# Two-layer transformer block with a router, fp32 by split fp32r: the weights' split and loads in another order at the start, lin2's pieces and the router's logits at other places in the turn, other orders in the first and last turns

### What is the reference?

```python
x = x + attn(layernorm(x))          # q, k, v with 16 heads of 16
#   attn: scores k.q, softmax over the queries (axis -2), sum over keys,
#         gelu (erf), / sqrt(512), @ out_w
#         x = ln(src + attn_out) * ln1_g + ln1_b
#         ff = gelu(x @ lin1) @ lin2        # 256 -> 1024 -> 256
#         returns ln(x + ff) * ln2_g + ln2_b
x = x + ffn(layernorm(x))
#   ffn:  logits = xt @ router_w (8 experts), softmax, top 2, renormalised
#         out = (gelu_tanh(xt @ w1 + b1) @ w2 + b2) * sum of the two weights
```

### What was edited?

**Start.** SyncE loads x, Wqk, two constants, Wv, Wo and the gains, each early weight with a semaphore of its own. Behind element 1's rows stand the first piece of F1 and seven small loads (`load_small`). Five late pieces that stood before turn -1 and the two that stood behind a wait there go to the end of turn -1 and into turn 0. VectorE makes the statistics first and then splits Wqk, Wv and Wo in the order of their use (`split_early`); Wr and the bias rows are split at the end of turn -1 (`split_rows`). Two sets of zeros are written by GpSimd instead of VectorE. q and k of the second half of element 0 are kept in `hs` instead of `aT`, so that ScalarE does not wait there for the first half to be written; both key loads stand ahead of the second half's writes.

**Turn 0.** `project_shift` stands at group 4 and writes to bank `BL[0]`. GpSimd's splits of late weights are cut into steps (gain, copy, two halves of the subtraction), listed by group in `LATE_STEPS`; the pieces of W2 are split at the end of turn 0 and the start of turn 1, and F1's first piece in turn -1.

**Turn 1.** On VectorE the split of the attention and the first norm stand ahead of lin2's norm. GpSimd's part of that norm moves to the end of turn 1 and, for the norm ahead of the router, to the start of turn 2.

**All turns.** Six entries of `PLACES` move: lin2's pieces 5, 6 and 7 each go to place 2 of a group whose places 0 and 1 hold projection pieces, pieces 14 and 15 move by a place, and the router's logits are made in four parts instead of two. `SPLIT_AT` has 6 for 7.

**Last turns.** In turns 32 and 33 TensorE's order is written out: the transposes first (the second one into bank PV), then lin2 with the router and two of ffn1's eight pieces between its pieces; VectorE orders its steps to it.

```diff
+        rows_raw = praw[:, 0:D]
+        shift_raw = praw[0:2, D:2 * D]
+        rows_hi = W2[:, 1, 0, :]
...
-        def qkhl(job, part):
+        def qkhl(i, job, part):
+            if isinstance(i, int) and i == -1 and job >= 2:
+                return hs[:, job - 2, part, :]
             return aT[:, part, job % 2, :]
...
+        def n_bank(i, pr):
+            return PV if isinstance(i, int) and i >= B and pr == 1 else QL
...
-            (0, 0, "F", 2), (0, 1, "F", 3), (1, 0, "Q", 2), (1, 1, "Q", 3), (0, 2, "F", 4), (3, 0, "Q", 4),
+            (0, 0, "F", 2), (0, 1, "F", 3), (0, 2, "F", 4), (1, 0, "Q", 2), (1, 1, "Q", 3), (1, 2, "F", 5),
...
-        SPLIT_AT = (0, 2, 4, 7, 9, 11)
+        SPLIT_AT = (0, 2, 4, 6, 9, 11)
...
+            def load_small():
+                sp.dma_start(early[3][0], wr.rearrange("p a b -> p (a b)")).then_inc(s_w, 16)
+                sp.dma_start(masks[:], masks_in).then_inc(s_w, 16)
+                sp.wait_ge(s_zero, 1)
+                sp.dma_start(rows_raw[0:4, :], rows).then_inc(s_w, 16)
...
+                if nxt and not cur:
+                    load_late(0)
+                    load_small()
                 if nxt:
                     keep_q(0)
                     keep_k(0)
+                if isinstance(i, int) and i == 0:
+                    load_late(4)
+                    load_late(5)
                 if cur:
                     load_k(i, 1, 0)
                     load_k(i, 1, 1)
                 if nxt:
                     load_q(0)
+                    if not cur:
+                        load_k(0, 0, 0)
+                        load_k(0, 0, 1)
                     keep_q(1)
                     keep_k(1)
...
                     load_q(1)
+                if isinstance(i, int) and i == -1:
+                    sp.wait_ge(s_wlo, 3)
+                    for n in (2, 3, 1):
+                        load_late(n)
...
-            pe.wait_ge(s_wlo, NW)
-            pe.wait_ge(s_rows, 2)
-            pe.wait_ge(s_const, 1)
-            pe.wait_ge(s_kzero, 2)
+            pe.wait_ge(s_c0, 32)
...
-                    for n in range(2 * part, 2 * part + 2):
+                    for n in range(part, part + 1):
...
+                    if gr == 4 and isinstance(i, int) and i == 0:
+                        project_shift()
...
+                if not cur and not nxt:
+                    n_transposes(0)
+                    if prv:
+                        lin2(0)
+                        lin2(1)
+                    n_transposes(1)
+                    if prv:
+                        lin2(2)
+                        lin2(3)
+                    for n in range(CH):
+                        router(n)
                 if old:
                     ffn1(0)
+                    if prv and not cur:
+                        for n in range(4, 10):
+                            lin2(n)
                     ffn1(1)
+                    if prv and not cur:
+                        for n in range(10, 16):
+                            lin2(n)
...
-                    if job == 2:
+                    if job == 2 and cur:
                         act.wait_ge(s_qscr[0], 32 * (i + 2))
...
+            def split_early(n):
+                raw, w, _src = early[n]
+                dve.tensor_copy(part_of(w, 0), raw).then_inc(s_whi, 1)
+                dve.wait_ge(s_whi, n + 1)
+                dve.tensor_tensor(part_of(w, 1), raw, part_of(w, 0).bitcast(F32), ALU.subtract).then_inc(s_wlo, 1)
...
             stats0(0, 0)
             stats0(0, 1)
+            dve.wait_ge(s_we[0], 16)
...
+            split_early(0)
+            dve.wait_ge(s_we[1], 16)
+            split_early(1)
...
-                        if kind == "R" and n == 1 and old:
+                        if kind == "R" and n == CH - 1 and old:
                             router_logits()
...
+                if isinstance(i, int) and i == 1:
+                    add_lin2(0)
+                    add_lin2(1)
+                    attention_split()
+                    add_attention(0)
+                    add_attention(1)
+                    norm1(0)
+                    norm1(1)
...
+            LATE_STEPS = ((), (), ((1, 1),), ((1, 2),), ((1, 3),), ((2, 0), (2, 1)), ((2, 2),), ((2, 3), (3, 0)),
+                          ((3, 1),), ((3, 2),), ((3, 3), (4, 1)), ((4, 2),), ((4, 3), (5, 1)), ((5, 2),), ((5, 3),), ())
```

More of the change, by code:

```diff
@@ L129, in build @@
         s_carried = sem("waits_carried")
-        s_w = sem("weights_loaded")
+        s_we = [sem(f"first_weights_loaded{n}") for n in range(3)]
+        s_c0 = sem("first_constants_loaded")
+        s_w = sem("constants_loaded")
+        s_gains = sem("gains_loaded")
         s_wl = [sem(f"late_weights_loaded{n}") for n in range(8)]
@@ L547, in project_v @@
                 def project_v(n):
+                    if n == 0 and not cur:
+                        pe.wait_ge(s_wlo, 2)
                     if n == 0 and cur:
@@ L602, in other, with project_shift @@
                         router(n)
-                if isinstance(i, int) and i == 1:
-                    pe.wait_ge(s_llo, NL)
+                def project_shift():
+                    pe.wait_ge(s_w, 16 * N_LOADS)
+                    for n in range(2):
+                        pe.wait_ge(s_wl[2 + n], 16)
+                    for k in range(FT):
+                        for kt in range(KT):
+                            mm = pe.matmul(BL[0][:, k:k + 1], (y1, x1)[kt][:].rearrange("p c d -> p (c d)")[:, k * P:(k + 1) * P],
+                                           ln1_c[:, 1, kt:kt + 1], start=(kt == 0), stop=(kt == KT - 1))
+                    mm.then_inc(s_bp, 1)
                 if cur:
@@ L704, in body @@
                         ffn2(k)
-                if isinstance(i, int) and i == -1:
-                    project_shift()
                 if cur:
@@ L1138, in body @@
                     router_weights()
+                    if prv and not cur:
+                        ffn2_lo(0)
+                        ffn2_lo(1)
                 if prv:
@@ L1141, in body @@
                     affine(2, m, 1, z, 1, s_ga)
+                    if not cur:
+                        ffn2_hi(2)
+                        ffn2_lo(2)
                     scale2(0)
                     scale2(1)
-                if old:
+                    if not cur:
+                        ffn2_hi(3)
+                        ffn2_lo(3)
+                if old and (cur or not prv):
                     ffn2_lo(0)
@@ L1169, in body @@
                     norm1(1)
-                if has_after(i):
+                if cur and has_after(i):
                     stats0(i + 2, 0)
@@ L1341, in body @@
                     shift_v(1)
-                if prv:
+                if prv and not (isinstance(i, int) and i == 1):
                     for pr in range(2):
                         ln_rstd(2, m, pr)
-                    for pr in range(2):
-                        ln_rstd(3, m, pr)
-                        for c in range(2 * pr, 2 * pr + 2):
-                            norm(3, m, xr[:, c, :], z[:, c, :], c)
+                    norms3(m)
                 if cur:
@@ L1358, in body @@
                                        ALU.add).then_inc(s_acopy, 1)
+                if nxt and not cur:
+                    split_whole(0)
                 if has_after(i):
@@ L1366, in body @@
                     shift_v(1)
+                if isinstance(i, int) and i == 1:
+                    for pr in range(2):
+                        ln_rstd(2, m, pr)
             turns(pool, body)
```

234 lines of the change are left out of this document (139 added, 95 removed), and 4 rows, old and new, of the table PLACES.

### What did one profiled run look like?

One profiled execution on the slowest core, in us unless ns is written; L12 is line 12 of the kernel. 1 busy time (PEld: TensorE's weight loads), 2 busy tenths in 40 slices (PEclk: granted clock), 3 DMA queues, 4 the chain that ended last, 5 costly groups with the idle time before them and its releaser, 6 DMA issues.

```text
span 3198.1 us, 69824 instructions
## 1 busy us (share of the span) xinstructions
PE 3091.7 (97%) x19616; PEld 2320.6 (73%) x19616; DVE 2377.8 (74%) x4979; ACT 2285.0 (71%) x5442; POOL 2005.7 (63%) x2619
## 2 busy tenths in 40 slices
PE   5889999999999999999999999999999999999998
PEld 3557777777777777677777777777777777777777
DVE  4668777778777778777778777778777778777763
ACT  3667877667877667877667877667877767877663
POOL 4766666666666666666666666666666666666653
PEclk8889999999999999999999999999999999999999
DMA  6333433233333233433233433233433233432200
GB/s 190 80 89 93 106 86 82 78 82 92 105 85 79 81 83 92 105 85 75 81 86 92 105 85 76 77 89 92 105 85 74 81 88 92 105 85 65 68 21 21
DMA packets 171255, 275.20 MB, mean 86 GB/s; under 512 B 13878, under 2 KB 63164, under 8 KB 171196
## 3 DMA queue, kind: packets, MB, share of 16 engines
q1 hardware_dynamic: 171196, 274.48, 32.9%
HBM read 173.76 MB, written 100.66 MB: 86 GB/s over the span
## 4 chain that ended last, share of the span: by engine, by line
PE 79%; ACT 6%; issue 5%; DVE 2%; POOL 0%; ACTq 0%; DVEq 0%; POOLq 0%
PE bl L478 18%; PE score L467 17%; PE pv L529 14%; PE score L513 12%; ACT E L798 6%; PE ql L467 5%; PE ql L457 4%; PE pv L467 3%; PE ql L587 2%; DVE negmax L978 2%; PE pv L457 1%; PE ql L449 1%; PE bl L449 1%; PE bl L442 1%; ACT aT L761 1%
## 5 line engine op out<-in xcount | busy, mean ns | idle before, releaser
L978 DVE TENSOR_REDUCE negmax<-score 128x1 f32<-128x512 f32 x2048 | 1294.0, 683 | 286.9 <-PE score L513 283.3
L798 ACT ACTIVATE E<-score,negmax 128x512 f32<-128x512 f32 x2048 | 1388.7, 689 | 131.7 <-DVE negmax L978 76.0
L513 PE MATMUL score<-qst,kst 128*128 128x512 f32 x2048 | 744.9, 423 | 35.7 <-ACT E L798 32.1
L1286 POOL TENSOR_TENSOR rZ<-Z,minus_c 128x4 f32<-128x4 f32 x480 | 485.5, 1011 | 353.4 <-ACT E L798 347.3
L513 PEld LDWEIGHTS score<-qst,kst 128*128 128x128 f32 x2048 | 357.9, 189 | 328.2 <-ACT E L798 246.3
L529 PE MATMUL pv<-E,vpad 128*32 128x512 f32 x4096 | 502.9, 608 | 5.5 <-DVE vpad L987 2.9
L478 PEld LDWEIGHTS bl<-W,hs 128*128 128x128 f32 x3072 | 435.0, 189 | 40.9 <-POOL hs L1267 6.1
L478 PE MATMUL bl<-W,hs 128*128 128x256 f32 x3072 | 449.9, 282 | 5.1 <-POOL hs L1267 5.1
L798 ACT ACTIVATION_READ_ACCUMULATOR E<-score,negmax 128x1 f32 x2048 | 417.2, 204 | 0.0
L467 PE MATMUL score<-xT,F 128*128 128x512 f32 x1536 | 373.5, 399 | 0.0
L467 PEld LDWEIGHTS score<-xT,F 128*128 128x128 f32 x1536 | 285.3, 189 | 90.0 <-issue 25.2
(11 more groups left out here) (140 smaller groups left out, 4608.9 us busy)
## 6 DMA issues: line engine op xcount, KB each, us to landing
qst<-q_scratch SPq DMA_DIRECT2D x256, 256.0 KB, 6.1
kst<-k_scratch SPq DMA_DIRECT2D x256, 256.0 KB, 4.1
k_scratch<-aT SPq DMA_DIRECT2D x192, 256.0 KB
q_scratch<-aT SPq DMA_DIRECT2D x128, 256.0 KB
xin<-in_x SPq DMA_DIRECT2D x32, 512.0 KB, 3.5
xr<-in_x SPq DMA_DIRECT2D x32, 512.0 KB, 3.6
out<-x SPq DMA_DIRECT2D x64, 256.0 KB, 2.2
g<-in_f SPq DMA_DIRECT2D x4, 512.0 KB, 6.8
```

What stands on the lines that cost most here:

```text
L513: pe.matmul(SB[j][:], kst[:, par, j, sc * P:(sc + 1) * P], qst[:, 4 * half + j, :], start=True, stop=True).then_inc(s_score, 1)
L798: act.activation(E[:, t % ES, :], SB[t % 4][:], ACT.Exp, bias=negmax[:, t:t + 1], accum_out=Z[:, t // 4, t % 4:t % 4 + 1]).then_inc(s_exp, 1)
L978: dve.tensor_reduce(negmax[:, t:t + 1], SB[t % 4][:], AX.X, ALU.max, negate=True).then_inc(s_max, 1)
L1286: pool.tensor_tensor(rZ[:, gr % 2, :], Z[:, gr, :], minus_c[:], ALU.pow).then_inc(s_rz, 1)
```

### What were the times without the change?

| what | us |
|---|---|
| median of 3 runs | 3198.7 |
| lowest and highest run | 3196.9, 3200.87 |
| the profiled execution, and its span | 3200.05, 3198.1 |
| first score | 56.08 |
| one turn in the loop (maximum to maximum) | 95.81 |

### Faster or slower?

Run time went down by 0.8%.

The changed kernel takes 3172.83 us in the median of 4 runs (3171.16 to 3176.36), the kernel before 3198.76 beside it (3196.9 to 3200.87): a ratio of 0.992, 95% interval 0.9908 to 0.9933, 25.9 us less. The profiled execution took 3171.16 us with a span of 3169.4.

What follows compares the result with a forecast made beforehand. TensorE bounds the middle turns (busy 95.05 of 95.81 us), with waits at the edges. Terms -17.4 + 1.0 - 6.1 - 9 - 5.5 = -37.0 gave 3162 us, range 3136 to 3178 (forecast case's own range 3150 to 3170).

Steps and rivals of the forecast that it cites:

- rival (1): Start: late-weight and scratch loads meet in one queue, or middle turns give 0; 4 to 12 us or 9; 3174, chance 0.22.
- signs of being wrong: Turn 0 growing over 5 us, `project_shift` waiting for W1, first router quarter waiting for `nT`, middle turn staying at 95.8.
- Norm before split: Start: statistics ahead of the weight split bring the first projection earlier, less 2.0 us lost by GpSimd; -10.4 us.
- Rival (3): Start: GpSimd's norm scalings wait until VectorE's weight split ends, 4 us more than taken; 3166, chance 0.07.
- Keys before the second half: Start: key loads ahead of the second half's writes, no ScalarE wait for scratch writes; first score 7 us earlier.
- Turn 0: Turn 0: uncovered `project_shift` costs 3.5 us, GpSimd's splits in steps save 2.5; together +1.0 us.
- Turn 1: Turn 1: attention split ahead of lin2's norm cuts TensorE's wait for `aT` from 9.75 to 3.68; -6.1 us.
- The middle turns: Moved lin2 pieces are hidden at their new places: -0.3 us a turn, -9 over 30 turns.
- the ring: Middle turns: the chain score, maximum, exp, score limits the pairs, not TensorE's own 5.95 us of work.
- Router in quarters: All turns: the same 16 router matmuls in four parts, one behind the last score; zero change.
- The last two turns: Turns 32 and 33: interleaving -2.5, second transpose in another bank -2, ffn1 waits halved -1; sum -5.5 us.
- Rivals (2) and (4): (2) middle-turn pairs fall to TensorE's 5.95: 3122, chance 0.11; (4) first router quarter waits for `nT`: 3222, chance 0.04.

Runs made afterwards that it cites:

- keys_behind: Changed kernel with the first key loads behind the second half's writes again, `hs` kept: 3174.89 us (one run).
- shift_two_w2: Changed kernel with `project_shift` in eight pieces over groups 4 to 7, F2's first half ahead of W1, W2's first-half split moved to turn 1: 3172.36 us.
- router_halves: Changed kernel with the router in halves at the old places, lin2's other pieces at the new ones: 3174.16 us.

### Why was the prediction right, and where it was not?

Forecast 3162, measured 3172.8: faster and inside the range, but 11 us off, outside the own range of the forecast's case (3150 to 3170) and 1 us from rival (1)'s 3174, which had a chance of 0.22. Part of that rival came: the middle turns gave almost nothing, W1 landed after `project_shift` wanted it (0.74 us), and GpSimd stood still on a split (4.49 us in turn 0). Its keys at the old 10.2 us did not come: from their first issue to the first score it is 7.6. Of the signs of being wrong two came, that wait for W1 and a middle turn that did not fall below 95.8 (95.98). Between 3163.0, the forecast for the profiled execution, and its 3171.16 us lie 8.2: 2.5 in turn 0, 1.4 in turn 1, 4.6 in turns 2 to 30, the rest below 0.5 each way. By its steps:

*Norm before split*: -10.4 summed, -11.06 measured, from two errors that cancel, which was luck. GpSimd loses 2.6 us where 2.0 were taken; the table load of 1.28 us, which left the way, was in no term. Rival (3), the norm blocked through the split, did not come: 2.6, not 6.

*Keys before the second half*: -7.0 summed, -6.2 measured (23.3 us from projection to first score, after 29.5), and the reason was the one given: the bytes ahead in the queue (`keys_behind`). First score: -17.24 for -17.4.

*Turn 0*: +1.0 summed, +3.48 measured. Its two terms held: the pair with `project_shift` grew by 4.02 for 3.5, the wait for W1 included, and GpSimd's steps gave -2.4 for -2.5 (two later pairs that took 7.38 and 7.12 us from sums to sums take 6.38 and 6.49, and the wait ahead of the last sums fell from 2.32 to 1.51). What failed is a term that stood at nothing: GpSimd's split of W2 now lies beside VectorE's second norm, and the second transposes wait 2.54 us instead of 0.57; `shift_two_w2` takes that back to 0.62. The reason for the first term, "nothing covers it", was wrong as well: two other waits lie on the same stretch, one of them for a write behind the late weights in the queue, which is rival (1)'s mechanism in turn 0 instead of at the start. So moving `project_shift` away won nothing.

*Turn 1*: the wait for `aT` fell by 6.06 us, as computed; the turn by 4.67. Of the rest 0.96 is the second half of the output projection (2.62 us at half clock, 1.66 before) and 0.46 the wait of the second transposes (0.34, now 0.80). Both go with the clock of the profiled execution: in the five kernels that stand 10.2 us at 1.2 GHz in this turn instead of 13.7, the second half takes 1.74 to 1.85, the wait is 0.34, and the turn takes 83.44 to 83.55, some 5.9 us less than before.

*The middle turns*: this step failed, and holds most of the 8.2 us. For the four pairs it had -0.11, -0.11, -0.35 and +0.24; they changed by 0, 0, -0.25 and +0.26, so -0.33 a turn was -0.03: the query pairs hid a lin2 piece at its old place as well as at the new one. In the pair from 1672.36 on TensorE is busy 6.29 of 6.48 us, where the prediction's sum of its matmuls gave 5.95; that the ring holds the pairs, and not TensorE, stays argued. "Router in quarters: zero" was +0.18 a turn in work, and its real effect, the clock, was not in the text: six stretches fewer, each worth 1.6 us (one in turn 2, one in turn 31, four between). The prediction read a turn at full clock and never looked at the turns that were not.

*The last two turns*: -5.5 summed, -6.2 measured, which is near by luck, for -1.6 of it is the clock in turn 31, in no term. Turn 32 gave -2.1 (from the end of turn 31's lin1 to turn 33's first transposes, 44.5 to 42.4 us; -2.5 summed). Turn 33 up to ffn1 gave -3.0 (-2 summed), but only 1.3 of it are waits (2.14 and 1.41 ahead of transposes and router, now 2.22 in all); the rest is transposes and router at the higher clock. ffn1 took 13.98 instead of 13.37 (-1 summed, +0.6 came). Its time above 11.36 goes with the clock, not with the waits: in seven kernels here with the same turn 33 and the same 2.22 us of wait the half-clock stretch there lasts 3.4 us instead of 6.8, and ffn1 takes 12.96 to 13.00.

Rivals (2) and (4) fell as argued: no pair's median in the middle turns came under 6.48, and the first router quarter did not wait.

### What carries over to other kernels?

Ask of a load that is moved not only whether it lands in time, but which transfer now stands behind it in its queue and who waits for that. Before a bare piece of work is priced, look at what the other engines wait for in the same stretch: three waits side by side cost one here, and removing two gained nothing. Price what a moved piece lands beside on the other engines, too: a GpSimd split beside VectorE's norm cost 2 us. And read a loop's clock over all its turns, not over one: nearly the whole gain in turns 2 to 31 came from six short stretches at half clock.

### What was not expected of the hardware?

The granted clock fell to 0.50 right behind 16 router matmuls of 16 columns, with TensorE hardly idle ahead of it (busy 3.23 of the 3.40 us from 840.00 on in `router_halves`), in five or six of the 30 turns 2 to 31; with the same 16 in four places it did so in none of these turns, in any of eleven kernels. VectorE and GpSimd delay each other in both directions: `rstd` goes from 1.41 to 3.10 us beside VectorE's split, a VectorE instruction from 0.16 us to 2.31 beside GpSimd.
